# A graph network's first layer: every fourth one-hot tile of the degree count made by ScalarE, and the keys made ahead of the count

## The chip, the cores and the metric

The kernel runs on one core of a Trainium2 chip. The metric is the device time of one execution in microseconds. The engines are TensorE (PE; PEld are its weight loads), VectorE (DVE), ScalarE (ACT), GpSimd (POOL) and SyncE (SP); SP, ACT and POOL also issue transfers.

## The reference

Four graph layers are applied in a row to x (100000 nodes, 96 features) over 25000 edges sorted by target. Only the first is touched:

```python
edge_index = jnp.stack([src, dst])
h = jnp.maximum(_layernorm(x, axis=-1), 0.0)
x = x + _L0_gnn_ref(h, edge_index, 100000)
# _L0_gnn_ref(x, edge_index, num_nodes):
row, col = (edge_index[0], edge_index[1])
deg = jnp.bincount(row, length=num_nodes).astype(x.dtype)
deg_inv_sqrt = jnp.where(deg > 0, jax.lax.rsqrt(jnp.maximum(deg, 1.0)), 0.0)
norm = deg_inv_sqrt[row] * deg_inv_sqrt[col]
msg = x[col] * norm[:, None]
out = jax.ops.segment_sum(msg, row, num_segments=num_nodes)
```

So the number of edges of every source node (its degree) must be counted before any message can be scaled. The three layers behind it are a network with edge weights, one with batch norms, and an attention layer.

## The kernel before

The program is a sequence of blocks, each with its own instruction streams for the five engines, and a barrier at the end of each. The first block holds this layer; its order is written out by hand and every hand-over is a semaphore.

The 25000 edges are 200 tiles of 125 (ET = 200, EP = 125), a group is 4 tiles (GT), so there are GR = 50 groups. In the first block:

- SP loads the indices, copies x to x1 in 16 pieces of 2.3 MB (line 457), waits for the keys (s_keyed, line 460), stores them to key_table, and then loads for each group the keys (KEY), the source row (ROW) and the edge attributes (e4), two to four groups ahead.
- VectorE makes index tiles, among them lo_f and hi_f: the two parts, 128 and 784 values (HI), of the place of a source node in a table of 128x784. Then comes the **degree count** (lines 719 to 725): for each tile it compares a row of integers, iota_h, with lo_f and with hi_f of each edge, which gives one-hot rows hot_lo (125x128) and hot_hi (125x784). TensorE multiplies them (two matmuls of 392 columns, line 621) and adds all tiles up in PSUM (plook). There are two buffers of rows, so tile t waits for the matmuls of tile t-2 (s_deg).
- Behind the count VectorE computes the keys of the look-up (lines 727 to 733, key_h, in [100 tiles, 2, 125] layout), turns the sums into a half-precision table (deg_h, s_table), and enters the **loop over 50 groups**: hot rows of the keys (HOT, line 755), the degrees found, statistics of the gathered rows, targets (to) and factors (fac). TensorE looks the degrees up (line 641) and sums messages with the same source (line 653). ScalarE scales messages (line 593) and copies the sums to l_tot (line 572, s_tot).
- POOL gathers rows of x by target (line 520, 200 instructions) and adds l_tot to x1 by an indirect transfer (line 538, 200 instructions). It issues the gathers of the first 24 groups (96 tiles), from group 12 on only when the group four back has landed; then per group it waits for l_tot, for to, and for the landing of the group's predecessor (s_sent), issues 4 adds and 2 to 4 more gathers. l_tot and to have R = 4 buffers.
- ScalarE also zeroes agg1 in 49 pieces of 768 KB (clear, line 564), the first before its first wait of the loop, the others one per group.

Of the kernel before, what the change touches and what calls it, by code (L numbers as in the profile page):

```python
# [133 lines left out]
def build(nc, A, out):  # L134
# [33 lines left out]
    with ctx:  # L168
        def sb(name, shape, dt=F32, c=ctx):
            return c.enter_context(nc.sbuf_tensor(name, shape, dt))  # L170
# [9 lines left out]
        def sem(name):  # L180

            phase_sems.append(nc.alloc_semaphore(name))
            return phase_sems[-1]
# [150 lines left out]
        with ExitStack() as c:  # L334
# [21 lines left out]
            chunk_f = sb("chunk_f", [NP, LC], c=c)  # L356
            hot_hi = sb("hot_hi", [EP, 2, HI], F16, c)
            hot_lo = sb("hot_lo", [EP, 2, NP], F16, c)
            zero_h = sb("zero_h", [1, NP + HB], F16, c)
# [8 lines left out]
            KEY = [sb(f"l0_key{k}", [NP, 2, GE], F16, c) for k in range(2)]  # L368
            HOT = [sb(f"l0_hot{k}", [NP, 2, LC, GE], F16, c) for k in range(2)]
            found = sb("l0_found", [EP, 2, GT, LH], c=c)  # L370
            deg = sb("l0_deg", [EP, 2, GT], c=c)
# [28 lines left out]
            s_fill, s_vs, s_const, s_sel, s_join = sem("fills_done"), sem("l0_steps"), sem("consts_ready"), sem("selects_ready"), sem("joins_compared")  # L400
            s_cols, s_turned, s_ints, s_keyed = sem("rows_as_floats"), sem("rows_turned"), sem("indices_ready"), sem("keys_ready")
            s_begun, s_need = sem("groups_begun"), sem("needs_summed")
            s_hot, s_deg, s_table = sem("hot_ready"), sem("degrees_added"), sem("degree_table_ready")
# [38 lines left out]
            with nc.Block() as block:  # L442
# [112 lines left out]
                def _(act):  # L555
# [4 lines left out]
                    act.dma_start(agg1[FULL * BLK:N, :].rearrange("(p g) f -> p (g f)", g=TAILG), zeros[0:TAILP, 0:TAILG * D]).then_inc(agg1_ready, 16)  # L560

                    def clear(b, n):

                        act.dma_start(full[:, bass.ds(b, n), :], zeros[:, :].rearrange("p (a n) -> p a n", a=1).to_broadcast([NP, n, NG * D])).then_inc(agg1_ready, 16)
# [41 lines left out]
                def _(pe):  # L606
# [10 lines left out]
                    def degrees(t):  # L617
                        for k in range(2):
                            pe.wait_ge(s_hot, 2 * t + k + 1)
                            for h in range(2):  # L620
                                last = pe.matmul(plook[:, h, 0:HB], hot_lo[:, k, :], hot_hi[:, k, h * HB:(h + 1) * HB],
                                                 start=False, stop=False, skip_group_check=True)
                            last.then_inc(s_deg, 1)
                    loop(pe, ET // 2, degrees)
                    for h in range(2):
# [50 lines left out]
                def _(v):  # L676
# [41 lines left out]

                    def hots(t):
                        for k in range(2):  # L720
                            if started(t):
                                v.wait_ge(s_deg, 2 * t + k - 1)
                            v.tensor_scalar(hot_lo[:, k, :], iota_h[:, 0:NP], lo_f[:, bass.ds(2 * t + k, 1)], None, ALU.is_equal)
                            v.tensor_scalar(hot_hi[:, k, :], iota_h[:, 0:HI], hi_f[:, bass.ds(2 * t + k, 1)], None, ALU.is_equal).then_inc(s_hot, 1)
                    loop(v, ET // 2, hots)

                    for k, of in enumerate((src_row_i, dst_row_i)):
# [4 lines left out]
                        me.settle()  # L732
                    v.sem_inc(s_keyed, 1)
                    v.wait_ge(s_deg, ET + 1)
                    for h in range(2):
# [1450 lines left out]
```

## Time and profile before

| | us |
|---|---|
| median of 3 runs | 3812.02 |
| lowest, highest | 3806.25, 3815.86 |
| the profiled execution | 3822.88 |
| its span, first to last instruction | 3821.1 |

| engine | busy us | share of the span |
|---|---|---|
| DVE | 2819.4 | 74% |
| PE | 2682.2 | 70% |
| POOL | 2376.2 | 62% |
| ACT | 1551.0 | 41% |

A share is an average over all blocks. What counts for this change is what goes on in the first block, up to 914 us, where the next block's first instruction stands; there the timelines of the engines and the list of waits say who is late. The profiled execution is 10.9 us longer than the median.

### The profile page before, as it was taken

What the parts mean: (1) busy time and instruction counts of PE and PEld (TensorE: products, weight loads), DVE (VectorE), ACT (ScalarE), POOL (GpSimd) and SP (SyncE); (2) the same over time, 40 slices, a digit from 0 to 9 for tenths busy, and PEclk for the clock granted to TensorE, in tenths of its full rate; (3) what the DMA queues carried; (4) which work ended last, traced back from release to release, by engine and by line L of the source; (5) the groups of instructions that cost most, each with busy time, mean ns of one, the idle gap of its engine ahead of it and who ended that gap; (6) DMA issues with size and microseconds to landing.
All of it is one profiled execution on the core that took longest, in us unless ns stands there. A gap on an engine that the chain in (4) does not pass through costs nothing. (4 is left out here: it accounts for less than half of the span.)

```text
span 3821.1 us, 68766 instructions
## 1 busy us (share of the span) xinstructions
PE 2682.2 (70%) x16255; PEld 2066.5 (54%) x16255; DVE 2819.4 (74%) x10751; ACT 1551.0 (41%) x3221; POOL 2376.2 (62%) x1826
## 2 busy tenths in 40 slices
PE   6688878874999688888886678773443288886332
PEld 1277767763666465665564455553333277776221
DVE  7888888864887699999997888973444488885332
ACT  0022222212454688888885344431111066662000
POOL 6478777776886777773332655534555565552777
PEclk9888888875777899999998898995555588886555
DMA  9666666665332677776664777756777532221222
GB/s 320 169 133 135 132 122 132 132 103 60 78 79 57 181 225 220 221 225 207 203 205 123 208 216 221 219 161 179 204 208 208 143 80 73 73 74 35 61 60 46
DMA packets 575757, 566.81 MB, mean 148 GB/s; under 512 B 409420, under 2 KB 465158, under 8 KB 574851
## 3 DMA queue, kind: packets, MB, share of 16 engines
q1 hardware_dynamic: 359425, 393.50, 37.0%
q0 software_dynamic: 185600, 85.32, 13.4%
q10 hardware_dynamic: 30594, 86.60, 6.6%
q14 instruction: 106, 0.87, 0.1%
q8 instruction: 32, 0.52, 0.1%
HBM read 344.66 MB, written 259.93 MB: 158 GB/s over the span
## 5 line engine op out<-in xcount | busy, mean ns | idle before, releaser
L538 POOL DMA_INDIRECT x_table<-l_tot,l_to x200 | 403.6, 2018 | 128.3 <-DMA x_table<-l_tot,l_to 73.3
L1288 POOL DMA_INDIRECT edge_rows<-x_table,dst_i x200 | 242.2, 1211 | 283.9 <-SPq L1260 195.6
L1876 POOL DMA_INDIRECT out_dram<-edge_rows,end_i x200 | 238.3, 1192 | 250.9 <-issue 157.4
L1529 POOL DMA_INDIRECT l_x<-x_table,l_idx x200 | 257.4, 1287 | 211.6 <-issue 181.7
L641 PEld LDWEIGHTS l_plook<-deg_h,l_hot 128*125 128x125 f16 x3200 | 327.1, 156 | 93.0 <-issue 92.9
L641 PE MATMUL l_plook<-deg_h,l_hot 128*125 128x196 f16 x3200 | 335.9, 274 | 40.1 <-DVE l_sq L766 27.1
L1529 POOL DMA_INDIRECT l_x<-out_dram,l_idx x200 | 246.5, 1232 | 178.7 <-issue 170.9
L520 POOL DMA_INDIRECT l_x<-in_x_dram,dst_i x200 | 251.1, 1255 | 116.8 <-issue 92.2
L972 POOL DMA_INDIRECT out_dram<-l3b_o,l3b_idx x200 | 242.4, 1212 | 120.6 <-issue 116.7
L1364 PE MATMUL n_pt<-ident,n_c 128*96 128x128 f32 x1566 | 209.6, 277 | 127.5 <-ACT n_c L1342 122.9
L1342 ACT ACTIVATE n_c<-n_x,n_shift,n_rstd 128x96 f32<-128x96 f32 (+1 forms) x783 | 290.2, 458 | 10.8 <-DVEq L1439 10.8
L1037 POOL DMA_INDIRECT l_x<-x_table,l_idx x200 | 248.6, 1243 | 69.4 <-issue 52.2
L1275 POOL DMA_INDIRECT agg_table<-edge_rows,end_i x200 | 238.2, 1191 | 79.2 <-issue 75.5
L956 PE MATMUL l2b_pcar<-l2b_car,l2b_side 2*125 2x97 f32 x400 | 98.3, 422 | 247.8 <-DMA l2b_car<-carry_table 246.6
L1364 PEld LDWEIGHTS n_pt<-ident,n_c 128*96 128x96 f32 x1566 | 170.7, 129 | 154.2 <-ACT n_c L1342 98.6
L1389 PEld LDWEIGHTS n_pz<-WsT,n_h 97*128 97x128 f32 x1566 | 209.1, 194 | 53.4 <-issue 2.7
L956 PEld LDWEIGHTS l2b_pcar<-l2b_car,l2b_side 2*125 2x125 f32 x400 | 87.5, 321 | 261.2 <-DMA l2b_side<-side_table 206.6
L1924 DVE TENSOR_TENSOR n2b_x<-n2b_po,n2b_x 128x384 f32<-128x384 f32 (+1 forms) x100 | 55.1, 557 | 235.0 <-PE n2b_po L1902 232.6
L956 PE MATMUL l3b_pcar<-l3b_car,l3b_side 1*125 1x104 f32 x400 | 99.5, 425 | 179.0 <-DVE l3b_t L963 169.1
L653 PE MATMUL l_ptot<-l_msg,l_same 125*125 125x96 f32 x1000 | 153.5, 322 | 99.8 <-ACT l_msg L593 99.8
L1299 ACT ACTIVATE n_h<-n_pt 96x512 f32<-96x512 f32 (+1 forms) x392 | 208.6, 583 | 18.0 <-PE n_pt L1364 17.3
L1888 ACT ACTIVATE n2b_fa<-n2b_ft,node_ac 96x1024 f32<-96x1024 f32 (+1 forms) x50 | 61.7, 1234 | 355.4 <-DMA n2b_ft<-f_table 351.1
(280 smaller groups left out, 7616.8 us busy)
## 6 DMA issues: line engine op xcount, KB each, us to landing
n_x<-x_table SPq DMA_DIRECT2D x145, 384.0 KB, 3.3
x_table<-in_x_dram SPq DMA_DIRECT2D x16, 2343.8 KB
n_ag<-agg_table SPq DMA_DIRECT2D x97, 384.0 KB
x_table<-n_x SPq DMA_DIRECT2D x97, 384.0 KB
f_table<-n_f ACTq DMA_DIRECT2D x97, 384.0 KB, 3.9
agg_table<-zeros ACTq DMA_DIRECT2D x48, 768.0 KB, 4.7
l_row<-in_dst_dram SPq DMA_DIRECT2D x101, 244.1 KB
n2b_ft<-f_table SPq DMA_DIRECT2D x49, 384.0 KB
```

Source lines behind the costliest of these rows:

```text
L520: pool.indirect_dma_start(X[:, t, :], None, A["x"], bass.IndirectOffsetOnAxis(ap=dst_i[:, t:t + 1], axis=0)).then_inc(landing, 16)
L538: pool.indirect_dma_start(x1, bass.IndirectOffsetOnAxis(ap=to[g % R][:, u:u + 1], axis=0), TOT[g % R][:, u, :], None, compute_op=ALU.add). ...
L641: last = pe.matmul(plook[0:EP, u, k * LH:(k + 1) * LH], H[:, k, j, u * EP:(u + 1) * EP], deg_h[:, s, j, :], start=(j == 0 and s == 0), sto ...
L956: last = pe.matmul(self.pcar[k][:, u * self.w:(u + 1) * self.w], self.side[at.slot][0:self.n, u * EP:(u + 1) * EP], self.car[at.slot][0:se ...
L972: pool.indirect_dma_start(table, bass.IndirectOffsetOnAxis(ap=idx[at.slot][:, u:u + 1], axis=0), rows[at.slot][:, u, :], None, bounds_chec ...
L1037: pool.indirect_dma_start(X[at.slot][:, u, :], None, x1, bass.IndirectOffsetOnAxis(ap=idx[at.slot][:, u:u + 1], axis=0)).then_inc(s_gat[at ...
L1275: pool.indirect_dma_start(agg1, bass.IndirectOffsetOnAxis(ap=end_i[:, t:t + 1], axis=0), U[:, t, 0:D], None, bounds_check=top, oob_is_err= ...
L1288: pool.indirect_dma_start(U[:, t, 0:D], None, x2, bass.IndirectOffsetOnAxis(ap=dst_i[:, t:t + 1], axis=0)).then_inc(s_xd, 16)
L1342: last = act.activation(C1[T][0:P, g, :], X[o.slot][0:P, g, :], ACT.Relu, bias=shift[T][0:P, g:g + 1], scale=norm[T].rstd[0:P, g:g + 1])
L1364: last = pe.transpose(p[:, g // 4, (g % 4) * P:(g % 4 + 1) * P], C[at.pair()][0:P, g, :], ident[0:P, 0:P])
L1529: pool.indirect_dma_start(X[at.slot][:, u, :], None, table, bass.IndirectOffsetOnAxis(ap=idx[at.slot][:, u:u + 1], axis=0)).then_inc(s_gat ...
L1876: pool.indirect_dma_start(out, bass.IndirectOffsetOnAxis(ap=end_i[:, t:t + 1], axis=0), U[:, t, 0:D], None, bounds_check=top, oob_is_err=F ...
```

## The change

The hot rows get four buffers (CNT = 4) in place of two; they lie in the memory of HOT, which the loop uses only later. Of every four tiles VectorE builds the first three by comparing, as before. ScalarE builds the fourth: it takes the distance, Abs(iota - lo), with the negated index as its bias column (minus_f, two new VectorE instructions), and then Relu(1 - distance), which is 1 where the distance is 0 and 0 elsewhere; the same with hi. TensorE takes the tiles in the old order. ScalarE's whole count runs ahead of its first clear of agg1 and of the loop. The keys are computed ahead of the count.

```diff
+            CNT = 4
+            spot = lambda k, at, n: HOT[k][0:EP, :, :, :].rearrange("p a c e -> p (a c e)")[:, at:at + n]
+            hot_hi = [spot(0, k * HI, HI) for k in range(CNT)]
+            hot_lo = [spot(1, k * NP, NP) for k in range(CNT)]
+            far_hi, far_lo = spot(1, CNT * NP, HI), spot(1, CNT * NP + HI, NP)
...
@@ ScalarE
+                    act.wait_ge(s_minus, 1)
+                    act.wait_ge(s_const, 11)
+
+                    def last_hot(t):
+                        if started(t):
+                            act.wait_ge(s_deg, CNT * t)
+                        tile = bass.ds(CNT * t + CNT - 1, 1)
+                        act.activation(far_lo, iota_h[:, 0:NP], ACT.Abs, bias=minus_f[:, 0, tile]).then_inc(s_far, 1)
+                        act.activation(far_hi, iota_h[:, 0:HI], ACT.Abs, bias=minus_f[:, 1, tile]).then_inc(s_far, 1)
+                        act.wait_ge(s_far, 2 * t + 2)
+                        act.activation(hot_lo[CNT - 1], far_lo, ACT.Relu, bias=ones[0:EP, 0:1], scale=-1.0)
+                        act.activation(hot_hi[CNT - 1], far_hi, ACT.Relu, bias=ones[0:EP, 0:1], scale=-1.0).then_inc(s_hota, 1)
+                    loop(act, ET // CNT, last_hot)
@@ TensorE
-                        for k in range(2):
-                            pe.wait_ge(s_hot, 2 * t + k + 1)
+                        for k in range(CNT):
+                            if k < CNT - 1:
+                                pe.wait_ge(s_hot, (CNT - 1) * t + k + 1)
+                            else:
+                                pe.wait_ge(s_hota, t + 1)
@@ VectorE
-                    def hots(t):
-                        for k in range(2):
-                            if started(t):
-                                v.wait_ge(s_deg, 2 * t + k - 1)
-                            v.tensor_scalar(hot_lo[:, k, :], iota_h[:, 0:NP], lo_f[:, bass.ds(2 * t + k, 1)], None, ALU.is_equal)
-                            v.tensor_scalar(hot_hi[:, k, :], iota_h[:, 0:HI], hi_f[:, bass.ds(2 * t + k, 1)], None, ALU.is_equal).then_inc(s_hot, 1)
-                    loop(v, ET // 2, hots)
-
+                    me.done(v.tensor_scalar(minus_f[:, 0, :], lo_f[:, :], -1.0, None, ALU.mult))
+                    me.done(v.tensor_scalar(minus_f[:, 1, :], hi_f[:, :], -1.0, None, ALU.mult))
+                    me.settle()
+                    v.sem_inc(s_minus, 1)
                     for k, of in enumerate((src_row_i, dst_row_i)):
...
                     v.sem_inc(s_keyed, 1)
+
+                    def hots(t):
+                        for k in range(CNT - 1):
+                            if started(t):
+                                v.wait_ge(s_deg, CNT * t + k + 1 - CNT)
+                            v.tensor_scalar(hot_lo[k], iota_h[:, 0:NP], lo_f[:, bass.ds(CNT * t + k, 1)], None, ALU.is_equal)
+                            v.tensor_scalar(hot_hi[k], iota_h[:, 0:HI], hi_f[:, bass.ds(CNT * t + k, 1)], None, ALU.is_equal).then_inc(s_hot, 1)
+                    loop(v, ET // CNT, hots)
```

ScalarE's stream, from its first transfers to its first copy of the loop (l_hot is the memory that the hot rows share with HOT, e4T the transposed attributes). Before:

```order
L558 DMA x_table<-zeros 125x384
L560 DMA agg_table<-zeros 96x672
L564 DMA agg_table<-zeros 128x2x768
L578 ACT_TABLE_LOAD
L578 ACTIVATE e4T<-pe 5x500
```

and with the change:

```order
L564 DMA x_table<-zeros 125x384
L566 DMA agg_table<-zeros 96x672
L575 ACT_TABLE_LOAD
L575 ACTIVATE l_hot<-iota_h,minus_f 125x128
L576 ACTIVATE l_hot<-iota_h,minus_f 125x784
L578 ACTIVATE l_hot<-l_hot,ones 125x128
L579 ACTIVATE l_hot<-l_hot,ones 125x784
...
L584 DMA agg_table<-zeros 128x2x768
L598 ACTIVATE e4T<-pe 5x500
```

The four ACTIVATE instructions, in 50 turns, now stand between the table load and the first clear of agg1.

VectorE's stream from hi_f to the degree table (one pair of rows stands for all tiles). Before:

```order
L716 SCALAR_TENSOR_TENSOR hi_f<-bits_i,h_f 125x200
L723 TENSOR_SCALAR hot_lo<-iota_h,lo_f 125x128
L724 TENSOR_SCALAR hot_hi<-iota_h,hi_f 125x784
...
L699 TENSOR_SCALAR key_i<-src_row_i 100x250
L729 TENSOR_SCALAR key_i<-src_row_i 100x250
L731 TENSOR_TENSOR key_h<-key_i 100x250
...
L736 CAST deg_i<-l_plook 128x392 x2
```

and with the change:

```order
L739 SCALAR_TENSOR_TENSOR hi_f<-bits_i,h_f 125x200
L742 TENSOR_SCALAR minus_f<-lo_f 125x200
L743 TENSOR_SCALAR minus_f<-hi_f 125x200
L722 TENSOR_SCALAR key_i<-src_row_i 100x250
L748 TENSOR_SCALAR key_i<-src_row_i 100x250
L750 TENSOR_TENSOR key_h<-key_i 100x250
...
L758 TENSOR_SCALAR l_hot<-iota_h,lo_f 125x128
L759 TENSOR_SCALAR l_hot<-iota_h,hi_f 125x784
...
L764 CAST deg_i<-l_plook 128x392 x2
```

The keys moved from behind the count to ahead of it, together with the two negated rows, and nothing stands between the count and the table any more.

## Rows read from the trace of the kernel before

**Rows 1.** Stretch: busy us (count) of PE, PEld, DVE, ACT, POOL; clock; DMA; GB/s

```profile
205.00:770.00 565.00, 471.78 (x3701) 405.59 (x3701) 493.19 (x2367) 132.83 (x329) 443.60 (x253) 0.83 0.65 131
```

**Rows 2.** Line 538, idle time by releaser: us, times

```profile
  DMA x_table<-l_tot,l_to: 73.3, 30
  ACT l_tot L572: 0.3, 1
```

**Rows 3.** POOL's timeline: start, length (us), engine, line, operation, count, [idle before]

```profile
137.48 1.30 POOL L520 DMA_INDIRECT l_x<-in_x_dram,dst_i  x1 [23.97 <-DMA l_x<-in_x_dram,dst_i]
211.75 2.03 POOL L538 DMA_INDIRECT x_table<-l_tot,l_to  x1 [0.30 <-issue]
...
899.03 1.98 POOL L538 DMA_INDIRECT x_table<-l_tot,l_to  x1 [3.56 <-DMA x_table<-l_tot,l_to]
```

**Rows 4.** ScalarE's timeline, the copies that feed the adds

```profile
192.47 0.49 ACT L572 ACTIVATE l_tot<-l_ptot 125x384 f32<-125x384 f32 x1 [2.51 <-PE l_ptot L653]
...
882.32 0.49 ACT L572 ACTIVATE l_tot<-l_ptot 125x384 f32<-125x384 f32 x1 [4.60 <-PE l_ptot L653]
```

**Rows 5.** Timeline of the count, all engines, 106 to 108 us

```profile
106.33 0.26 DVE L723 TENSOR_SCALAR hot_lo<-iota_h,lo_f 125x128 f16<-125x128 f16 x1
106.36 0.11 PEld L621 LDWEIGHTS l_plook<-hot_hi,hot_lo 125*128 125x128 f16 x2 [0.59 <-DVE hot_hi L724]
106.49 0.42 DVE L724 TENSOR_SCALAR hot_hi<-iota_h,hi_f 125x784 f16<-125x784 f16 x1
...
107.02 0.25 DVE L723 TENSOR_SCALAR hot_lo<-iota_h,lo_f 125x128 f16<-125x128 f16 x1
...
107.66 0.11 PEld L621 LDWEIGHTS l_plook<-hot_hi,hot_lo 125*128 125x128 f16 x2 [0.58 <-DVE hot_hi L724]
```

**Rows 6.** The same near 46 us, at a lower clock

```profile
45.67 0.13 PEld L621 LDWEIGHTS l_plook<-hot_hi,hot_lo 125*128 125x128 f16 x2 [0.81 <-DVE hot_hi L724]
...
46.65 0.25 DVE L723 TENSOR_SCALAR hot_lo<-iota_h,lo_f 125x128 f16<-125x128 f16 x1 [0.34 <-PE l_plook L621]
```

**Rows 7.** VectorE's timeline, begin and end of the count

```profile
15.29 0.26 DVE L723 TENSOR_SCALAR hot_lo<-iota_h,lo_f 125x128 f16<-125x128 f16 x1
...
158.83 0.27 DVE L699 TENSOR_SCALAR key_i<-src_row_i 100x250 int32<-100x250 int32 x1
...
161.13 1.04 DVE L736 CAST deg_i<-l_plook 128x392 int32<-128x392 f32 x2
...
163.65 1.48 DVE L743 CAST deg_h<-deg_i 128x784 f16<-128x784 int32 x2
169.56 2.39 DVE L755 TENSOR_SCALAR l_hot<-l_key,chunk_f 128x500 f16<-128x500 f16 x8 [4.44 <-DMA l_key<-key_table]
```

**Rows 8.** ScalarE's groups by form: count | busy us, mean ns | idle before

```profile
L291 ACT ACTIVATE l_w<-l_w,eps_col 125x8 f32<-125x8 f32 x100 | 29.4, 294 | 85.8 <-DVE l_w L276 85.7
L1652 ACT ACTIVATE l_rt<-l_pr,msg_bias 96x500 f32<-96x500 f32 x50 | 33.6, 672 | 82.0 <-PE l_pr L1704 81.8
L1888 ACT ACTIVATE n2b_fa<-n2b_ft,node_ac 96x1024 f32<-96x1024 f32 x49 | 60.7, 1240 | 348.4 <-DMA n2b_ft<-f_table 344.0 <-PE n2b_po L1902 4.4
L593 ACT ACTIVATE l_msg<-l_x,l_fac 125x96 f32 x160 | 61.6, 455 | 222.1 <-DVE l_fac L823 222.1
```

**Rows 9.** ScalarE's timeline, three in a row

```profile
188.79 1.17 ACT L593 ACTIVATE l_msg<-l_x,l_fac 125x96 f32<-125x96 f32 x3
```

**Rows 10.** ScalarE's queue, the first clear of agg1

```profile
6.84 0.48 ACTq L564 DMA_DIRECT2D agg_table<-zeros  x1
```

**Rows 11.** SP's queue around its wait for the keys

```profile
115.64 0.24 SPq L459 DMA_DIRECT2D Wedge<-in_L_gnn_b_edge_dram  x1
161.06 0.32 SPq L461 DMA_DIRECT2D key_table<-key_h  x1
```

**Rows 12.** Stretches at the copy's end, columns as in rows 1

```profile
120.00:122.00 2.00, 1.52 (x6) 0.34 (x6) 1.87 (x7) 0.00 (x0) 0.00 (x0) 1.00 0.99 339
128.00:130.00 2.00, 1.52 (x7) 0.34 (x8) 1.85 (x7) 0.00 (x0) 0.00 (x0) 1.00 1.09 164
```

More of the change, by code:

```diff
@@ L356, in build @@
             chunk_f = sb("chunk_f", [NP, LC], c=c)
-            hot_hi = sb("hot_hi", [EP, 2, HI], F16, c)
-            hot_lo = sb("hot_lo", [EP, 2, NP], F16, c)
+            minus_f = sb("minus_f", [EP, 2, ET], c=c)
             zero_h = sb("zero_h", [1, NP + HB], F16, c)
@@ L369, in build @@
             HOT = [sb(f"l0_hot{k}", [NP, 2, LC, GE], F16, c) for k in range(2)]
+            CNT = 4
[3 more added lines that the diff above has]
+            far_hi, far_lo = spot(1, CNT * NP, HI), spot(1, CNT * NP + HI, NP)
+            assert ET % CNT == 0 and CNT * HI <= 2 * LC * GE and (CNT + 1) * NP + HI <= 2 * LC * GE
             found = sb("l0_found", [EP, 2, GT, LH], c=c)
@@ L401, in build @@
             s_cols, s_turned, s_ints, s_keyed = sem("rows_as_floats"), sem("rows_turned"), sem("indices_ready"), sem("keys_ready")
+            s_minus, s_far, s_hota = sem("minus_ready"), sem("distances_ready"), sem("last_hot_ready")
             s_begun, s_need = sem("groups_begun"), sem("needs_summed")
@@ L617, in degrees @@
                     def degrees(t):
-                        for k in range(2):
-                            pe.wait_ge(s_hot, 2 * t + k + 1)
+                        for k in range(CNT):
[3 more added lines that the diff above has]
+                                pe.wait_ge(s_hota, t + 1)
                             for h in range(2):
-                                last = pe.matmul(plook[:, h, 0:HB], hot_lo[:, k, :], hot_hi[:, k, h * HB:(h + 1) * HB],
+                                last = pe.matmul(plook[:, h, 0:HB], hot_lo[k], hot_hi[k][:, h * HB:(h + 1) * HB],
                                                  start=False, stop=False, skip_group_check=True)
                             last.then_inc(s_deg, 1)
-                    loop(pe, ET // 2, degrees)
+                    loop(pe, ET // CNT, degrees)
                     for h in range(2):
```

## The prediction

> **What bounds the kernel now.** I read the first 900 us of the trace, the only part that the edit can reach. Up to 160 us VectorE and TensorE count degrees; then a loop of 50 groups runs until a little over 900 us, and a barrier closes the block. The table by stage comes first [rows 1]: in the loop VectorE is busy 493 us of 565, TensorE 472, POOL 444. By these shares VectorE looks like the bound, so the next view is who waits for whom. The idle time in front of POOL's scatter-adds went to landings of its own earlier scatter-adds, 73.3 us in 30 waits. Only 0.3 us, once, is put down to ScalarE, whose copy l_tot is what POOL needs from the whole other pipeline [rows 2]. So POOL sets the end of the loop, with its own issues and their landings.
>
> POOL's timeline says where that chain begins [rows 3]. POOL issues 96 gathers before its first add. The 49th of them waits 24 us for the landing of group 8's gathers, which lie behind the copy of x to x1, and goes out at 137.48. From there 48 gathers take 211.75 - 137.48 = 74.3 us, 1.55 us each, and the first add starts at 211.75. None of it waits for the count.
>
> ScalarE had the first l_tot ready at 192.47 + 0.49 = 192.96 and the last, the 50th, at 882.81 [rows 4]; POOL took them up at 211.75 and 899.03 [rows 3]. **The slack is 18.8 us for the first group** and 16.2 for the last; over all 50 pairs of such rows it lies between 14.1 and 23.9, the small ones among the last three, and POOL's waits [rows 2] show no shortage anywhere. What comes before the lookup has that much room. A shorter count enlarges a lead that nobody uses.
>
> **The count, before.** In an undisturbed stretch the weights of a tile load at 106.36, VectorE starts the next row of that slot at 107.02, 0.66 us later, and its second tile of the pair is loaded at 107.66 [rows 5]; two tiles take 1.30 us. At the lower clock of TensorE the same answer takes 46.65 - 45.67 = 0.98 us [rows 6]. The count runs from 15.29 to about 160, that is 0.72 us a tile [rows 7].
>
> **The count, after.** Per turn of four tiles VectorE builds three. The pair at 106.33 and 106.49 [rows 5] shows 0.16 us to the start of the long row, and that row is 0.42 long, so three tiles are about 1.7 us. TensorE needs at most 4 x 0.66 = 2.6 us if each tile is taken singly, and most are queued. ScalarE builds the fourth tile with four dependent instructions, and it starts each turn only when all four tiles of the turn before are added, its own as last. That makes a closed ring: ScalarE, TensorE, ScalarE.
>
> No row shows Abs or Relu on a half-precision row of 784, so I work it out from neighbours [rows 8]. With a bias column an ACTIVATE of 8 columns takes 0.294 us, one of 500 (from PSUM) 0.672; one of 1024 with scale and bias columns takes 1.240. The slope between 500 and 8 is 0.77 ns a column; between 1024 and the 96-column form with the same two operands (0.455) it is 0.846. I take 0.29 + 0.82 x N: 784 columns are 0.93 us, 128 columns 0.39. Bounds: 0.90 with the smaller slope, 1.03 if I scale from the two-operand row (1.240 - 240 x 0.846 ns). Three of those 96-column ones take 1.17 us in a row instead of 3 x 0.455 = 1.37, so one overlaps the next by 0.1 us [rows 9].
>
> One turn: Abs of 128 columns 0.29 (overlapped), Abs of 784 to its end 0.93, the wait on its own semaphore 0.05, Relu of 128 0.29, Relu of 784 to its end 0.93, hand-over to TensorE 0.05, TensorE to the waiting engine 0.66: 3.20 us. Some tiles fall into stretches of the lower clock (0.98 instead of 0.66); for one turn in six that adds 0.05. **P = 3.25 us a turn, 0.81 us a tile, against 0.72 before.** Ends: 2.9 (slope 0.77, no wake-up costs) and 3.6 (two-operand price twice over, or the low clock throughout: 3.20 + 0.32 = 3.52). So the change makes the count longer, not shorter.
>
> A page of the Trainium skill says that this is to be expected: ScalarE: Activation LUTs, Rules for kernel authors, names VectorE, not ScalarE, for relu and other simple arithmetic. The trace agrees for one tile: 0.42 us for a long row on VectorE. If the count set the end, following the rule by leaving the row on VectorE would be worth the lengthening worked out next.
>
> **Sum for the pipeline.** The two negated index rows cost VectorE about 2 x 0.2 us (an instruction on 100x250 is 0.27 long before overlap [rows 7]), the keys 161.13 - 158.83 = 2.3 us; both stand ahead of the count now. It begins at 15.3 + 0.4 + 2.3 = 18.0 instead of 15.3. ScalarE's first turn needs only the negated rows, so it is covered by this; its table load is covered by the waits before it. The first turn ends near 20.9, the last at 20.9 + 49 x 3.25 = 180.2. Then VectorE converts the table: the same four steps as from 161.13 to 165.13, 4.0 us, plus 0.1. The keys landed long before, so the 4.44 us wait of 169.56 [rows 7] is gone, and the lookup's hot rows start at 184.3. That is **14.7 us later** than 169.56; as a formula, D = 49 x P - 144.5. The first l_tot is then ready at 192.96 + 14.7 = 207.7, still 4 us ahead of POOL's 211.75. The cover that hides the 14.7 us is POOL's 48 late gathers; without it all 14.7 would count.
>
> **Sum for POOL.** Two things move it. First, the clear of the first 768 KB of agg1 leaves ScalarE's queue at 6.84 [rows 10], inside the copy of x, and now goes out after the loop of the count, near 180. At the copy's 339 GB/s [rows 12] that frees up to 2.3 us; nothing may come of it, since POOL waits on its own queue. Second, SP was through with the copies at 116 and stood at the wait for the keys until 161.06 [rows 11]. Now it goes on at 116: two key stores (98 KB), then two key loads of 250 KB, two row loads of 244 KB. They reach the transfer engines around 127, just when the backlog of gathers drains at 164 GB/s with the engines full [rows 12], which is what releases POOL at 137.48. 1.1 MB at 339 GB/s is 3.2 us, at 164 GB/s 6.6 us; part of it falls behind the landing that POOL waits for. Bounds 0 and +5; I take +2.5.
>
> The page DMA: Bandwidth & Descriptors of the Trainium skill, SWDGE vs HWDGE vs iDMA, states that each transfer engine goes round-robin between the queues that POOL and SP feed. By it the early loads would take turns with the waiting gathers, which is the upper half of that range; the slow gathers beside the copy point the same way.
>
> Sum: -2.3 + 2.5, and nothing from the count: +0.2 us. Against the profiled execution (3822.88 us, span 3821.1) that gives 3823; against the median 3812.02 it gives **3812 us**.
>
> **The rivals.**
> 1. *ScalarE's ring is longer than the slack.* From D = 18.8, that is P = 3.33 us, every 0.1 us of a turn costs 4.9 us, as POOL's first add then waits for l_tot. At P = 3.6 the first lookup is 31.9 us late and the kernel 13 us slower: 3825. For it: my P is only 0.08 below the deciding point, and two of its terms have no row. Against it: to lose over 0.3% (11.4 us) P must pass 3.56. Chance of a loss over 0.3%: 0.11; of a smaller, visible delay another 0.2.
> 2. *The count does set the end, and the ring is quick.* With P = 2.9 the pipeline starts 2.4 us early; with VectorE as limit (1.7 us a turn, and 2.6 by TensorE) D = -17, giving 3795. That needs POOL's chain to hang on the pipeline, and rows 2 say it doesn't. 0.03.
> 3. *The landings fall otherwise.* The waits for landings, 73.3 us, depend on where the clears and loads fall between the adds. With the pipeline's lead down from 19 to 4 us, the phases differ until the ring of four buffers holds it again; a fifth of these waits more or less is 15 us. Over 0.3% faster 0.04, over 0.3% slower 0.03.
> 4. *The edit does not lengthen anything*: the count stays at 145 us because ScalarE is as quick as the old ring (P = 2.9). The time is the same 3812; part of the likeliest case's share.
>
> **How the numbers follow.** The likeliest case, all within the slack or a few us beyond it, has 0.79. A measurement of this kernel can tell about 0.3%, 11.4 us, from no change. Faster by more: 0.03 + 0.04 = 0.07. Slower by more: 0.11 + 0.03 = 0.14. The range: below, 12 us for rival 3 and the 2.3 us of the clear, not all at once, 3800; above, +5 for the early loads and most of rival 1, 3828.
>
> **What would show it.** In the changed kernel's profile: a turn of ScalarE's four instructions of 3.25 us (between 3.1 and 3.4), the long ones near 0.93; the last matmul of the count near 180; no wait for l_key, hot rows at 184; POOL's 49th gather between 135 and 142, its first add at 212 (209 to 217) without a wait for l_tot; the last group's adds again near 899. A wait of that first add for ScalarE would make rival 1 true; a first add clearly before 209 would show that the gathers hang on something that I don't see. A change elsewhere than in the first 900 us would make the prediction wrong altogether.

## The result and the profile after

| | before | changed |
|---|---|---|
| median (lowest to highest) | 3806.99 us (3784.56 to 3820.59) | 3825.61 us (3812.56 to 3837.99) |
| profiled execution, span | 3821.1 us | 3819.4 us |
| ratio of times, 95% interval | | 1.0054 (1.0039 to 1.0068) |

The change costs about 0.5%, some 20 us, where the prediction said no difference and gave a loss over 0.3% a chance of 0.14. The two profiled spans even stand the other way round: the time from POOL's last add to the end of the program lies between 2902 and 2927 us from one profiled execution to the next, whatever the edit. So single profiles are used here to find a place, and ratios to measure.

**The count.** First the stretches of the changed kernel (columns as in rows 1), cut so that TensorE's clock can be followed:

```profile
15.00:25.00 10.00, 5.05 (x16) 1.94 (x16) 8.68 (x27) 4.96 (x8) 8.17 (x7) 1.00 1.03 334
25.00:35.00 10.00, 6.94 (x25) 2.46 (x23) 5.88 (x18) 7.44 (x12) 7.92 (x7) 0.65 0.95 319
...
60.00:80.00 20.00, 16.26 (x48) 5.78 (x46) 10.39 (x34) 13.92 (x23) 15.14 (x13) 0.50 1.04 341
15.00:160.00 145.00, 110.83 (x322) 39.39 (x323) 79.33 (x255) 99.31 (x161) 76.90 (x64) 0.54 0.88 273
205.00:770.00 565.00, 466.82 (x3783) 405.73 (x3782) 504.82 (x2439) 134.15 (x331) 433.66 (x247) 0.85 0.64 132
```

Before, the same 145 us had a granted clock of 0.93:

```profile
15.00:160.00 145.00, 110.22 (x402) 24.18 (x402) 123.10 (x405) 0.00 (x0) 75.48 (x62) 0.93 0.86 272
```

TensorE is busy for the same 110 us in both, but in the changed kernel that is 322 matmuls instead of 402, because from about 28 us on it runs at 0.50, the level of 1.2 GHz. The last row is the loop, which answers to rows 1: its clock and its shares are close to those before (clock 0.85 and 0.83, TensorE busy 467 us and 472).

ScalarE's timeline (start, length, engine, line, operation, [idle before]) shows the ring at both levels:

```profile
22.13 0.40 ACT L575 ACTIVATE l_hot<-iota_h,minus_f 125x128 f16<-125x128 f16 x1 [3.80 <-PE l_plook L644]
22.44 0.93 ACT L576 ACTIVATE l_hot<-iota_h,minus_f 125x784 f16<-125x784 f16 x1
23.40 0.40 ACT L578 ACTIVATE l_hot<-l_hot,ones 125x128 f16<-125x128 f16 x1
23.71 0.93 ACT L579 ACTIVATE l_hot<-l_hot,ones 125x784 f16<-125x784 f16 x1
25.34 0.40 ACT L575 ACTIVATE l_hot<-iota_h,minus_f 125x128 f16<-125x128 f16 x1 [0.70 <-PE l_plook L644]
28.89 0.40 ACT L575 ACTIVATE l_hot<-iota_h,minus_f 125x128 f16<-125x128 f16 x1 [1.03 <-PE l_plook L644]
...
188.22 0.40 ACT L575 ACTIVATE l_hot<-iota_h,minus_f 125x128 f16<-125x128 f16 x1 [1.03 <-PE l_plook L644]
...
191.76 0.40 ACT L575 ACTIVATE l_hot<-iota_h,minus_f 125x128 f16<-125x128 f16 x1 [1.03 <-PE l_plook L644]
...
224.42 0.49 ACT L592 ACTIVATE l_tot<-l_ptot 125x384 f32<-125x384 f32 x1 [2.51 <-PE l_ptot L676]
```

The second turn lasts 25.34 - 22.13 = 3.21 us. From the third on a turn lasts 3.54, as 191.76 - 188.22 does; from the second to the fiftieth the mean is (191.76 - 22.13) / 48 = 3.53. ScalarE's own part is the same in both, so the difference is TensorE's answer, 1.03 us of idle time in place of 0.70. TensorE's timeline shows its side of it, the eight matmuls of a turn as one row:

```profile
24.70 1.65 PE L644 MATMUL l_plook<-l_hot 125*128 125x392 f16 x8 [0.75 <-ACT l_hot L579]
27.91 2.79 PE L644 MATMUL l_plook<-l_hot 125*128 125x392 f16 x8 [1.57 <-ACT l_hot L579]
...
190.79 2.79 PE L644 MATMUL l_plook<-l_hot 125*128 125x392 f16 x8 [0.75 <-ACT l_hot L579]
```

At the high level 1.65 us of work are followed by 1.57 us of waiting for ScalarE; the matmuls after that pause are the first at the low level, and it stays there to the end, with a pause of 0.75 us in every turn. In the kernel before TensorE's pauses, one to a pair of tiles, are shorter, 0.5 us near 40 us and 0.19 us here:

```profile
106.36 1.11 PE L621 MATMUL l_plook<-hot_hi,hot_lo 125*128 125x392 f16 x4 [0.19 <-DVE hot_hi L724]
```

**What follows the count.** VectorE's timeline, to be set beside rows 7:

```profile
18.55 0.25 DVE L758 TENSOR_SCALAR l_hot<-iota_h,lo_f 125x128 f16<-125x128 f16 x1
...
195.96 1.04 DVE L764 CAST deg_i<-l_plook 128x392 int32<-128x392 f32 x2 [5.16 <-PE l_plook L649]
200.26 2.58 DVE L783 TENSOR_SCALAR l_hot<-l_key,chunk_f 128x500 f16<-128x500 f16 x8 [0.16 <-DVE deg_h L771]
```

The lookup's hot rows no longer wait for the keys, but they start 200.26 - 169.56 = 30.7 us later than before. The first l_tot is ready at 224.42 + 0.49 = 224.91, 32 us after that of rows 4.

POOL's timeline, which answers to rows 3:

```profile
135.57 1.21 POOL L526 DMA_INDIRECT l_x<-in_x_dram,dst_i  x1 [24.44 <-DMA l_x<-in_x_dram,dst_i]
207.06 1.31 POOL L526 DMA_INDIRECT l_x<-in_x_dram,dst_i  x1 [0.30 <-issue]
226.36 2.03 POOL L544 DMA_INDIRECT x_table<-l_tot,l_to  x1 [18.00 <-issue]
...
907.08 1.99 POOL L544 DMA_INDIRECT x_table<-l_tot,l_to  x1 [0.30 <-issue]
```

POOL has issued its last gather by 207.06 + 1.31 = 208.37 and would have gone on to its first add. It stands for 18.00 us instead, and starts 1.45 us after l_tot is ready. The view of that line's idle time by releaser (us, times) answers to rows 2:

```profile
  issue: 72.8, 164
  DMA x_table<-l_tot,l_to: 57.0, 26
  ACT l_tot L592: 3.0, 10
```

A trap in reading: the 18 us stand under "issue", not under ScalarE's l_tot. The name of the releaser is inferred and was missed here; the times (l_tot ready at 224.91, the add at 226.36, nothing on POOL in between) say what it was. The targets that the add also needs (to) had been written long before, at 208.19 + 0.16 = 208.35. Seen by the names alone, ScalarE would be charged with 3.0 us.

### The profile page after: what moved, and what is told of

It is laid out like the page before. It is cut to its first block and busy times, and to the rows that moved or that the text cites. A ratio compares the mean times of both kernels' runs of the same rounds, so it can differ in the third digit from the quotient of the medians.

```text
span 3819.4 us, 68909 instructions
## 1 busy us (share of the span) xinstructions
PE 2686.9 (70%) x16255; PEld 2074.4 (54%) x16255; DVE 2793.1 (73%) x10653; ACT 1676.6 (44%) x3421; POOL 2369.8 (62%) x1826
## 3 DMA queue, kind: packets, MB, share of 16 engines
q1 hardware_dynamic: 359425, 393.50, 36.7%
## 5 line engine op out<-in xcount | busy, mean ns | idle before, releaser
L664 PEld LDWEIGHTS l_plook<-deg_h,l_hot 128*125 128x125 f16 x3200 | 312.2, 151 | 85.8 <-issue 85.8
L664 PE MATMUL l_plook<-deg_h,l_hot 128*125 128x196 f16 x3200 | 321.0, 267 | 40.5 <-DVE l_sq L794 33.1
```

What stands on the lines that cost most here:

```text
L664: last = pe.matmul(plook[0:EP, u, k * LH:(k + 1) * LH], H[:, k, j, u * EP:(u + 1) * EP], deg_h[:, s, j, :], start=(j == 0 and s == 0), sto ...
```

## Experiments

**Theory A**, formed from these two traces: the whole loss comes from the late first l_tot, it is late because ScalarE's ring is longer than the slack of 18.8 us allows, and the ring is that long because TensorE runs at the low level. **Rival B**: the keys and the early loads do it, by disturbing the gathers or the loop. **Rival C**: POOL's lead over l_tot, 19 us before, has a value of its own, so that losing it costs even where the first add isn't late. Kernels are timed against the kernel before, each in a group on one chip. The table sums up what the single runs show; times of the timeline are from each profile.

| run | first l_tot | first add | last add | ratio (95%) |
|---|---|---|---|---|
| before | 192.96 | 211.75 | 905.89 | |
| e9, before again | 194.26 | 212.09 | 895.55 | |
| changed | 224.91 | 226.36 | 907.08 | 1.0054 (1.0039 to 1.0068) |
| e4, changed again | 224.09 | 225.54 | 906.83 | 1.0038 (1.0022 to 1.0053) |
| e1, keys alone | 190.62 | 209.67 | 894.47 | 1.0009 (0.9990 to 1.0027) |
| e2, four buffers, no ScalarE | 162.95 | 210.71 | 894.67 | 1.0001 (0.9980 to 1.0022) |
| e3, 14 idle turns | 228.17 | 229.62 | 908.40 | 1.0073 (1.0045 to 1.0101) |
| e8, 4 idle turns | 199.25 | 211.72 | 896.56 | 1.0023 (1.0009 to 1.0038) |
| e10, e2 with 14 idle turns | 185.52 | 213.19 | 906.08 | 1.0025 (1.0005 to 1.0045) |
| e7, ring opened | 180.89 | 210.14 | 893.29 | 1.0005 (0.9989 to 1.0022) |
| e13, two idle matmuls a turn | 208.88 | 210.33 | 894.29 | 1.0011 (0.9998 to 1.0023) |
| e11, before with small copy rows | 200.48 | 201.93 | 885.46 | 0.9981 (0.9958 to 1.0003) |
| e12, e2 with small copy rows | 199.84 | 201.30 | 881.60 | 0.9979 (0.9959 to 0.9999) |
| e14, e12 with the keys in the copy | 150.67 | 175.76 | 872.36 | 0.9940 (0.9923 to 0.9956) |
| e15, the same, rows of 5 KB | 151.05 | 161.82 | 847.63 | 0.9874 (0.9853 to 0.9895) |

### The parts apart: e1 and e2

e1 is the kernel before with the keys ahead of the count:

```diff
+                    for k, of in enumerate((src_row_i, dst_row_i)):
+                        ...
+                    v.sem_inc(s_keyed, 1)
...
                     loop(v, ET // 2, hots)
... (the same lines are gone from behind the count)
```

> The kernel before, with nothing changed but the place of the keys: they are computed ahead of the count. Theory A (the changed kernel is slower because ScalarE's ring is longer than the slack in front of POOL's first add): the count ends 2.3 us later, the wait of 4.4 us for l_key is gone, POOL's first add stays within 3 us of 211.75, and the time is the same within 0.2%. Theory B (the ring costs nothing and the early key and row loads, which meet the gathers, do): POOL's 49th gather and its first add come later, and the time is up by up to 0.5%.

e2 is the changed kernel with VectorE building all four tiles of a turn; ScalarE's part of the count is gone, while the buffers and the early keys stay. (With ScalarE's part the delay of its first clear of agg1 goes too: in e2 the clear leaves the queue at 6.84 again, in the changed kernel at 193.18. e7 and e13 below keep it late.)

```diff
-                    act.wait_ge(s_minus, 1)
-                    ...
-                    loop(act, ET // CNT, last_hot)
@@ VectorE
-                        for k in range(CNT - 1):
+                        for k in range(CNT):
@@ TensorE
+                            pe.wait_ge(s_hot, CNT * t + k + 1)
```

> The changed kernel without ScalarE's part: four buffers, VectorE builds all four tiles, keys ahead of the count. Theory A: a tile costs VectorE 0.50 us or TensorE 0.34 to 0.66, so the count ends near 120 to 150 us, the first l_tot is 10 to 40 us earlier than in the kernel before, and the time is nevertheless the same within 0.2% as before, since POOL's first add stays near 209 to 212. Rival C (the lead of the pipeline over POOL has a value of its own, since POOL then never meets a late group): faster than before by 0.2 to 0.5%. Theory B: as slow as the changed kernel, 0.5% over before.

Measured: 1.0009 and 1.0001, both no change. The POOL timelines of e1 and of e2:

```profile
136.42 1.21 POOL L520 DMA_INDIRECT l_x<-in_x_dram,dst_i  x1 [23.12 <-DMA l_x<-in_x_dram,dst_i]
209.67 2.03 POOL L538 DMA_INDIRECT x_table<-l_tot,l_to  x1 [0.30 <-issue]
```

```profile
136.33 1.21 POOL L526 DMA_INDIRECT l_x<-in_x_dram,dst_i  x1 [22.96 <-DMA l_x<-in_x_dram,dst_i]
210.71 2.03 POOL L544 DMA_INDIRECT x_table<-l_tot,l_to  x1 [0.30 <-issue]
```

The 49th gather, at 137.48 before, comes at 136.4 and 136.3 with the early key stores and loads in the queues. They delay nothing, and B falls as far as it speaks of keys and loads. e2 shows the other half: its count is much shorter, and its first l_tot is ready at 162.95, 30 us before that of the kernel before, and the kernel isn't faster, since the first add still starts at 210.7. VectorE's timeline of e2 gives the price of a tile with four buffers:

```profile
80.21 0.24 DVE L741 TENSOR_SCALAR l_hot<-iota_h,lo_f 125x128 f16<-125x128 f16 x1
...
80.71 0.24 DVE L741 TENSOR_SCALAR l_hot<-iota_h,lo_f 125x128 f16<-125x128 f16 x1
...
138.64 2.56 DVE L766 TENSOR_SCALAR l_hot<-l_key,chunk_f 128x500 f16<-128x500 f16 x8 [13.27 <-DMA l_key<-key_table]
```

It is 80.71 - 80.21 = 0.50 us, against 0.72 before and 3.53 / 4 = 0.88 with ScalarE's help. The wait that the helper was to fill was a lack of buffers. The last line shows that in e2 the lookup then waits 13.27 us for its keys.

### A late l_tot without ScalarE: e3, and the changed kernel again: e4

e3 is the kernel before with idle copies between the count and the lookup; 14 turns of them were to delay it by some 35 us.

```diff
+                    def idle(t):
+                        for k in range(4):
+                            me.done(v.tensor_copy(bits_i[:, 0:3, :], bits_i[:, 3:6, :]))
+                            me.settle()
+                    loop(v, 14, idle, me)
```

> The kernel before with 14 turns of four idle copies on VectorE between the count and the degree table, about 38 us of delay and nothing else. Theory A: the first 18.8 us are covered, so POOL's first add comes about 19 us late and the time is up by 15 to 20 us (0.4 to 0.5%). Theory B (a late pipeline costs nothing, the loop catches up): the same time as before. If nothing were covered: 38 us, 1.0%.

> The changed kernel itself, for a second profile and for times on the same chip as the others. Theory A: ScalarE's turn is again 3.5 us at a granted clock of 0.5, POOL's first add again waits until about 226, the last adds end 10 to 20 us later than in the typical execution of the kernel before; 0.4 to 0.6% slower.

e3's POOL timeline, then that of e4:

```profile
229.62 2.04 POOL L538 DMA_INDIRECT x_table<-l_tot,l_to  x1 [17.70 <-issue]
```

```profile
225.54 2.03 POOL L544 DMA_INDIRECT x_table<-l_tot,l_to  x1 [17.78 <-issue]
906.83 1.99 POOL L544 DMA_INDIRECT x_table<-l_tot,l_to  x1 [0.30 <-issue]
```

e3 has nothing of the change in it, and shows its picture: the same wait, 17.7 us, under the same wrong name, and a loss of 0.73%. The l_tot came 35 us later and the first add 17.9; the slack took the rest. e4 repeats the loss of the changed kernel in another group of runs, 0.38%. The two intervals overlap; I take 0.38 to 0.54%, 14 to 21 us, for a first add that is 14 to 16 us late. The profiles place most of this and not all: the last adds of the changed kernel begin at 907.08 and 906.83, which is 11 to 12 us behind the 895.55 of e9, the kernel before profiled once more.

### The clock: e5, e6 and e13

The changed kernel, with 2 or 6 matmuls a turn that compute nothing used. They stand before TensorE's wait for ScalarE's tile and fill a part of its pause.

```diff
+                                for h in range(2):
+                                    pe.matmul(ptot[h % 2][0:EP, 0:HB], iota_h[:, 0:EP], iota_h[:, 0:HB], start=True, stop=True)
                                 pe.wait_ge(s_hota, t + 1)
```

> The changed kernel with 2 idle matmuls (iota by iota, into an unused bank) on TensorE in each turn, ahead of its wait for ScalarE's tile. Nothing else changes. If TensorE's granted clock of 0.5 in the count comes with its pause of 0.75 us a turn, and work in the pause brings it back: clock near 0.9, a turn of ScalarE near 3.2 us as in the first turn (25.34 - 22.13), first l_tot near 210. If the clock stays at 0.5, the idle matmuls take 0.66 us and just fit into the pause: turn 3.5 to 3.6 us, first l_tot near 225.

> The same with 6 idle matmuls. At the high clock they take 1.0 us and TensorE is busy 2.4 us of a 3.2 us turn; then the clock should be 0.9 or more, the first l_tot near 210 and POOL's first add near 211. If the clock stays at 0.5 they take 2.0 us, the turn grows to about 4.8 us and the first l_tot comes near 290.

> The kernel of e5 again (the changed kernel with 2 idle matmuls a turn), now timed. Its first l_tot came at 209.1, 1.5 us ahead of POOL, so the lead of the pipeline is nearly gone while POOL's first add is on time. Theory A (only a late first add costs): the same time as the kernel before within 0.2%. Rival C (the smaller lead costs by itself): 0.2 to 0.4% slower, nearly as slow as the changed kernel (0.38 and 0.54%).

A stretch of e5, and TensorE's timeline in e13, which is the kernel of e5 with its time measured:

```profile
60.00:120.00 60.00, 36.64 (x188) 16.81 (x189) 30.73 (x112) 46.06 (x75) 21.96 (x18) 1.00 1.00 330
```

```profile
63.92 1.62 PE L646 MATMUL l_plook<-l_hot 125*128 125x392 f16 x8 [1.26 <-ACT l_hot L579]
65.38 0.49 PE L643 MATMUL l_ptot<-iota_h 125*125 125x392 f16 x2
67.13 1.62 PE L646 MATMUL l_plook<-l_hot 125*128 125x392 f16 x8 [1.26 <-ACT l_hot L579]
```

Two idle matmuls of 0.49 us together, and the granted clock stays at 1.00 throughout; the turn is 67.13 - 63.92 = 3.21 us. (A turn has only one pause left, of 1.26 us, where the changed kernel had one of 1.57 before the clock fell.) The first add starts at 210.33, as early as in the kernel before (it still waits for l_tot, 2.19 us), and in the timed run the loss is down to 0.11%, with an interval that holds zero. Six idle matmuls do the same for the clock (1.00 in the same stretch), and e6's first add (212.88) comes no earlier than e5's (211.03). So the low level is the cause of the long turn and not something that goes along with it. In the changed kernel TensorE is busy 16.26 of 20 us at 0.50, and in e5 36.64 of 60 at 1.00: here the kernel with the larger busy share is the one at the lower level, so the share has to be read together with the level at which it was measured.

### The ring opened: e7

ScalarE's two Abs need only their scratch rows, not TensorE's answer, so they can go ahead of the wait:

```diff
... (distance(t) holds the two Abs)
+                            if started(t):
+                                act.wait_ge(s_hota, t)
+                            distance(t)
                             act.wait_ge(s_far, 2 * t + 2)
+                            if started(t):
+                                act.wait_ge(s_deg, CNT * t)
...
```

> The changed kernel with ScalarE's two distances (Abs) of the next turn moved ahead of its wait for TensorE; only the two Relu wait. ScalarE then needs 0.31 + 0.97 + 0.31 + 0.97 = 2.56 us a turn, and the ring Relu, TensorE, Relu 1.25 + 0.05 + 0.98 = 2.3 us; at a clock of 0.5 TensorE itself needs 8 x 0.33 = 2.65 us. Theory A: a turn of 2.6 to 2.8 us, first l_tot near 180 to 185, POOL's first add near 209, time the same as the kernel before within 0.2%. Theory B (the place of the ring doesn't matter): 0.4% slower as the changed kernel.

ScalarE's timeline of e7 and a stretch:

```profile
100.58 0.40 ACT L573 ACTIVATE l_hot<-iota_h,minus_f 125x128 f16<-125x128 f16 x1
103.23 0.40 ACT L573 ACTIVATE l_hot<-iota_h,minus_f 125x128 f16<-125x128 f16 x1
```

```profile
60.00:120.00 60.00, 41.44 (x180) 15.89 (x181) 38.51 (x135) 55.92 (x91) 22.05 (x18) 0.89 0.99 329
```

The turn falls to 2.65 us, nearly what the four instructions take on ScalarE back to back (0.31 + 0.97 + 0.31 + 0.97), at a mixed clock of 0.89. The first l_tot is ready at 180.89, 12 us earlier than before, and the ratio is 1.0005: the loss is gone, and the shorter count gains nothing. The first clear of agg1 is late here too (149.84), and in e13 (178.45), so the loss of the changed kernel isn't the moved clear's.

### The lead by itself: e8, e10, and before again: e9

e8 is e3 with 4 idle turns in place of 14, so that l_tot stays ahead of POOL. e10 puts 14 of them into e2, whose l_tot is early. e9 is the kernel before, profiled once more.

> The kernel before with 4 turns of four idle copies on VectorE behind the count, 10 us of delay (14 turns gave 35 us). Theory A: within the slack of 18.8 us, first add near 210, time the same within 0.2%. Rival C (the lead has a value of its own also inside the slack): up by 0.1 to 0.3%.

> The kernel before itself, for a second profile. Theory A: first l_tot near 190 to 193, POOL's first add near 210 to 212. In the five profiles whose first add was not held up the last add began at 893 to 898; if the 905.9 of the first profile was one slow pass through the loop, it is near 895 here, and the changed kernel's 907 is 12 us late; if 905 comes again, the changed kernel lost nothing in this block and theory A is wrong about where the time goes.

> The four-buffer kernel without ScalarE's part, with the 14 turns of idle copies (35 us). Its first l_tot was at 162.5 and should be at 197 now, inside the slack. Theory A: the same time as the kernel before within 0.2%, so the idle copies of e8 cost nothing by themselves and neither does a smaller lead. Rival C (a lead of 12 instead of 19 us costs 0.2%, as e8's 0.23% may say): up by 0.2 to 0.3%.

The first adds of e8 and e10:

```profile
211.72 2.03 POOL L538 DMA_INDIRECT x_table<-l_tot,l_to  x1 [0.30 <-issue]
```

```profile
213.19 2.03 POOL L544 DMA_INDIRECT x_table<-l_tot,l_to  x1 [0.30 <-issue]
```

Neither add waits for l_tot, and still e8 loses 0.23% and e10 0.25%, with intervals above zero; that is as much as rival C said. But the first lead can't be what they pay for: e8 has 12.5 us of it, e10 even 27.7, and e13, with 1.5 us, loses only 0.11%. In e10 the delay also came out at 22.6 us and not the planned 35, as the idle copies first fill the 13.27 us that e2's lookup waits for its keys. And e10's profile holds something else: its lead shrinks during the loop, and three later adds do wait for l_tot, at 522.59, 636.96 and 695.05, after 8.5 us of idle time together. The longest of them:

```profile
695.05 2.03 POOL L544 DMA_INDIRECT x_table<-l_tot,l_to  x1 [3.83 <-issue]
```

Its l_tot was ready at 693.90. Why the pipeline falls back there, and whether other executions of e10 do the same, no run shows. What e8 and e10 have in common are the idle copies on VectorE, and what those cost by themselves stays open. It follows that e3's 0.73% is not pure lateness either, and that e3 shows the mechanism better than the amount. e9 is useful for one thing: its last add is at 895.55, beside 905.89 in the first profile of the same kernel. That profile holds a pass through the loop that took 10 us longer.

### A version that beats both: e11, e12, e14 and e15

If POOL's first add is the bound, the gathers in front of it are the place to work. The 49th gather waits 24 us for the landing of earlier gathers beside the copy of x [rows 3]. The copy moves pieces in rows of 50 KB (one queue carries 359425 packets in the kernel before and 14592 more in e11, which is 16 pieces of 960 rows in place of 48), the gathers rows of 384 bytes. e11 is the kernel before with the same copy in rows of 2.5 KB; e12 does it on e2.

```diff
-                            sp.dma_start(x1[piece * k:piece * (k + 1), :], A["x"][piece * k:piece * (k + 1), :]).then_inc(s_copy[k % 2], 16)
+                            cut = lambda of: of[piece * k:piece * (k + 1), :].rearrange("r d -> (r d)").rearrange("(a p e) -> p a e", a=20, p=48)
+                            sp.dma_start(cut(x1), cut(A["x"])).then_inc(s_copy[k % 2], 16)
```

> The kernel before with the copy of x to x1 cut so that each of its 16 pieces moves as rows of 2.5 KB in place of 50 KB. If POOL's 49th gather waits until 137 because its rows take turns with rows of 50 KB, the gathers now keep up: 96 gathers at 1.5 us end near 160, POOL then waits for l_tot (near 190 to 195), and the kernel is 12 to 20 us faster (0.3 to 0.5%). If the gathers wait for the copy's bytes as such, or small rows slow the copy, nothing is gained.

> The four-buffer kernel (no ScalarE part, keys ahead) with the same small rows in the copy. Now both chains are short: gathers issued by about 160, first l_tot near 163 to 170. Theory A (POOL's first add is the later of its own gathers and the first l_tot): first add near 165 to 170 in place of 210, and if POOL keeps its pace the kernel is 35 to 45 us faster (0.9 to 1.2%); if VectorE and TensorE become the pace of the loop, 15 to 30 us.

POOL's timeline of e11, and SP's of e12:

```profile
157.61 1.21 POOL L521 DMA_INDIRECT l_x<-in_x_dram,dst_i  x1 [0.31 <-issue]
201.93 2.08 POOL L539 DMA_INDIRECT x_table<-l_tot,l_to  x1 [43.11 <-issue]
```

```profile
154.51 1.11 SPq L468 DMA_DIRECT2D key_table<-key_h  x1
169.88 0.43 SPq L476 DMA_DIRECT2D l_key<-key_table  x1
```

The gathers no longer wait for landings: in e11 all 96 are out by 159 us instead of 211, and the transfers as a whole pay for it (the stretches are in the last section). Now POOL stands 43 us, and what it waits for is l_tot. In e12 the count is over early, and it is no better, 40.8 us, as SP gets to the key stores only behind the copy, at 154.51. Both missed what was expected of them: 0.19 and 0.21%, where I had expected 0.3 to 0.5 and 0.9 to 1.2. So e14 puts the key stores and the loads of the first two groups between pieces of the copy. e15 is the same with rows of 5 KB (a=10).

```diff
                         for k in range(PIECES):
+                            if k == 4:
+                                ... (two weight loads)
+                                sp.wait_ge(s_keyed, 1)
+                                ... (the two key stores)
+                            if k == 8:
+                                sp.wait_ge(s_keys, 32)
+                                for n in range(2):
+                                    step(At(0, n))
...
-                        pipeline(sp, GR, 0, step)
+                        pipeline(sp, GR, 0, lambda at: None if at.fixed and at.n < 2 else step(at))
```

> The kernel of e12 (four buffers, VectorE alone, small rows in the copy), with SP's key stores and its loads for the first two groups put among the copy's pieces instead of behind the last one. In e12 POOL had its 96 gathers issued by 160 and then waited 41 us for l_tot, whose keys came only behind the copy. Theory A: first l_tot at 150 to 170, first add at 160 to 170 (the copy must have landed, near 155), last add 30 to 40 us before e12's 881.6, time 0.7 to 1.2% under the kernel before. If the loop's pace is set by VectorE and TensorE once POOL starts early: 0.3 to 0.6% under it.

> The same with rows of 5 KB in the copy. The copy should run nearer to the 339 GB/s of the 50 KB rows (the 2.5 KB rows gave 280), at the price of slower gathers. Theory A: the first add between 155 and 170, the time within 0.2% of e14.

POOL's timelines, of e14 and of e15:

```profile
175.76 2.06 POOL L548 DMA_INDIRECT x_table<-l_tot,l_to  x1 [14.61 <-issue]
```

```profile
161.82 2.03 POOL L548 DMA_INDIRECT x_table<-l_tot,l_to  x1 [0.30 <-issue]
847.63 1.99 POOL L548 DMA_INDIRECT x_table<-l_tot,l_to  x1 [0.30 <-issue]
```

e15 starts its first add at 161.82, with l_tot ready at 151.05, ends its loop at 847.63 and takes 3757.0 us where the kernel before takes 3804.51: 1.26% less. The first add is 50 us earlier than before and the time 48 us shorter; the two numbers agree. POOL is again bound by its own gathers. e14 gained 0.6%, where 0.7 to 1.2 were expected, and still stood 14.6 us in front of its first add although l_tot had been ready since 150.67; the copy in the smaller rows, which the add waits for as well, is the likely cause. Its landing has no row of its own, but the bytes moved fit: in e14's profile 290 GB/s from 165 to 170 us, 206 from 170 to 175 and 104 from 175 to 180, around the first add at 175.76, while e15's fall from 390 (150 to 155) to 200 (155 to 160) and 118 (160 to 165). I hadn't expected that the size of the rows would matter between 2.5 and 5 KB (e15 was to be within 0.2% of e14); it was worth half the gain. How much of that half is the earlier first add stays open: the two first adds differ by 14 us and the medians by 23, and e14's profiled execution was its longest, 3798.42 us against a median of 3779.82.

## Why the prediction was wrong, point by point

- **POOL sets the end of this block, and the first group has slack: right.** Its size was 1.45 us too large: 18.8 is the distance from l_tot to the add, and the add can't follow before 1.45 us. With 17.3 the runs come out: in e3 l_tot is 35.2 us later and the add 17.9, in the changed kernel 32.0 and 14.6. A shorter count is worth nothing: e2 and e7, right.
- **The ring and its parts: right.** 0.93 and 0.40 us for the two rows (0.93 and 0.39 said), 3.21 us for a turn at the high level (3.20 said). The Trainium skill, ScalarE: Activation LUTs, Rules for kernel authors, which gives simple arithmetic to VectorE, agrees with e2: 0.50 us a tile on VectorE alone, 0.88 with ScalarE's quarter.
- **The failed step is the term for the clock in ScalarE's turn: "Some tiles fall into stretches of the lower clock (0.98 instead of 0.66); for one turn in six that adds 0.05."** The low level held for every turn from the third on. So the term is 0.33 and not 0.05, P is 3.53 and not 3.25, and the formula gives D = 49 x 3.53 - 144.5 = 28.5 in place of 14.7; measured are 30.7. The prediction gives no row for one turn in six; it is close to the count before, whose granted clock of 0.93 means the low level in about one seventh of the time, with TensorE's pauses at 0.2 to 0.5 us. I had the right number at hand (3.52, "the low clock throughout") and used it as an end of the range, without asking what the new ring does to TensorE's work: at the high level it makes TensorE wait 1.57 us in a turn.
- **So rival 1 came true**, with its mechanism: the first add waits for l_tot. Its deciding point, D = 18.8, was 1.45 us too far out, as above. Its price, 13 us at P = 3.6, is below what was measured at P = 3.53: the add is 14.6 us late in the profile, and the time 14 to 21 us longer. So the loss passed 0.3% below the 3.56 that the prediction asked for. The margin of 0.08 us between 3.25 and the deciding 3.33 was named, and should have made the chance of a loss much larger than 0.11. The range up to 3828 holds the median of 3825.61.
- **Small terms.** The first turn ended at 22.13, not at 20.9; that and the steps up to the lookup are the 2 us between 28.5 and 30.7. The early loads (+2.5 us) were not seen: the 49th gather is not late in e1 or e2. So the Trainium skill's sentence on turns between the queues (DMA: Bandwidth & Descriptors, SWDGE vs HWDGE vs iDMA) changed nothing for these loads here. With the clear moved off as well, the changed kernel has that gather at 135.57. Over all profiles with the long copy rows it stands between 134.4 and 137.6 with the late clear (six) and between 136.3 and 138.5 with the early one (seven); a part of the clear's -2.3 us may be in that, but moving the clear alone was not tried.
- **The landings in the loop (rival 3)** played no part: 57.0 us of such waits in the changed kernel, 61.1 in e1, 73.3 in the profile of before whose loop took 10 us longer.

## What to carry to other kernels

Before an idle engine is given a share of the work, ask whether it closes a ring with the engine that consumes its result: the turn is then the sum of both, and the pause it leaves in TensorE can come with a lower clock, as here, which makes the turn longer again. Price such a ring at the lower clock unless a trace of a like pause shows otherwise, and where the forecast is nearer to the deciding point than this difference, let the chances say so. And look for the slack first: both versions with a clearly shorter count (e2, e7) moved nothing, while the engine that set the end was waiting for transfers beside another queue's large rows, and giving it room was worth 1.26%, together with four buffers and an earlier place for the keys and first loads. The smaller rows by themselves (e11) gave 0.19%, with an interval that holds zero.

## What the runs showed of the hardware that I had not expected

- **The clock.** After 1.65 us of matmuls and one pause of 1.57 us the granted clock was at 0.50, in the third turn, and it stayed there for 165 us, though TensorE was then busy 2.79 of every 3.54 us. Adding 0.49 us of idle matmuls to a turn kept it at 1.00 for the whole count, with a pause of 1.26 us in every turn.
- **Row size between queues.** Beside a copy in rows of 50 KB, POOL's gathers, in rows of 384 bytes, wait 24 us for a landing [rows 3]. Beside one in rows of 2.5 or 5 KB they go out about every 1.5 us with no such wait. The same stretch of before, e11 and e15 shows what it costs in bytes, the gathers' included, 336 GB/s against 278 and 280:

```profile
60.00:120.00 60.00, 45.78 (x175) 10.06 (x173) 51.92 (x174) 0.00 (x0) 21.07 (x18) 0.95 1.00 336
```

```profile
60.00:120.00 60.00, 42.94 (x160) 9.46 (x158) 50.77 (x160) 0.00 (x0) 47.81 (x41) 0.91 1.05 278
```

```profile
60.00:120.00 60.00, 58.60 (x236) 13.28 (x234) 60.00 (x235) 0.00 (x0) 48.10 (x40) 1.00 0.94 280
```

  In the same 60 us POOL issues 41 and 40 gathers instead of 18.
- **Idle copies** on VectorE ahead of the lookup come with a loss of 0.23 to 0.25% in e8 and e10. In e8's profile no wait of POOL for l_tot shows it; in e10's the three late adds may be a part. I have no explanation.
